# Overlapped projection blocks, paired additions on GpSimd and a C fetch per state in an eight-core hybrid layer

**Profiler page.** One profiled execution on the slowest core, in us unless ns is written; L12 is line 12 of the kernel. 1 busy time (PEld: TensorE's weight loads), 2 busy tenths in 40 slices (PEclk: granted clock), 3 DMA queues, 4 the chain that ended last, 5 costly groups with the idle time before them and its releaser, 6 DMA issues.

```text
span 3655.9 us, 40860 instructions; the slowest of 8 cores (3628.8 to 3655.9 us)
## 1 busy us (share of the span) xinstructions
PE 3066.2 (84%) x14288; PEld 1476.1 (40%) x14288; DVE 1372.4 (38%) x1925; ACT 1144.9 (31%) x1511; POOL 934.4 (26%) x622
## 2 busy tenths in 40 slices
PE   2576888688887689999997969774889999999899
PEld 1222333233364335455453433221744454555444
DVE  3555777577762221111111234557532111111122
ACT  1235777577732112222221113221221222222211
POOL 0014555455514441111113800000021111111173
PEclk9777999899966899999998989887679999999999
DMA  5059988788624468999995420000110589889663
GB/s 140 30 94 176 145 107 109 100 106 104 85 71 130 151 189 284 317 311 314 316 315 188 121 93 1 1 1 0 71 55 38 213 311 320 311 310 320 233 202 109
DMA packets 113717, 593.49 MB, mean 162 GB/s; under 512 B 10443, under 2 KB 34315, under 8 KB 92011
## 3 DMA queue, kind: packets, MB, share of 16 engines
q0 software_dynamic: 36896, 406.15, 42.6%
q1 hardware_dynamic: 52990, 172.61, 14.8%
q10 hardware_dynamic: 23632, 12.12, 1.4%
HBM read 557.95 MB, written 162.19 MB: 197 GB/s over the span
## 4 chain that ended last, share of the span: by engine, by line
PE 74%; DVE 8%; DMA 5%; issue 3%; ACT 3%; POOL 3%; another core or an unknown queue 2%; SPq 2%; DVEq 0%; ACTq 0%; POOLq 0%
PE psum L891 11%; PE psum L516 10%; PE psum L1069 9%; PE psum L1053 9%; PE psum L1041 9%; PE psum L907 6%; PE psum L1276 4%; PE psum L740 3%; POOL RING L678 2%; PE psum L1071 2%; PE psum L1055 2%; DMA CBT<-cmat 2%; PE psum L749 1%; PE psum L1300 1%
## 5 line engine op out<-in xcount | busy, mean ns | idle before, releaser
L891 PE MATMUL psum<-XNT,FWR 128*128 128x512 bf16 x2048 | 473.3, 395 | 111.6 <-DVE PRB L950 75.8
L678 POOL TENSOR_TENSOR RING<-RING,CBT 128x1024 f32<-128x1024 f32 x160 | 339.5, 2134 | 362.5 <-ACT RING L577 270.5
L516 PE MATMUL psum<-RING,DIAG 128*128 128x512 f32 x640 | 316.5, 626 | 106.2 <-POOL RING L678 105.5
L1086 ACT ACTIVATE HB<-psum,RT 128x256 bf16<-128x256 f32 x368 | 174.6, 474 | 609.6 <-PE psum L1041 601.3
L891 PEld LDWEIGHTS psum<-XNT,FWR 128*128 128x128 bf16 x2048 | 205.6, 101 | 376.0 <-issue 152.5
L1053 PE MATMUL psum<-FWR,XST 128*128 128x512 bf16 x1472 | 349.2, 380 | 0.0
L1069 PE MATMUL psum<-FWR,HB 128*128 128x512 bf16 x1472 | 349.2, 380 | 0.0
L616 DVE SCALAR_TENSOR_TENSOR RING<-psum,CF,RING 128x1024 f32<-128x1024 f32 x256 | 319.1, 1278 | 50.6 <-ACT RING L563 46.8
L1041 PE MATMUL psum<-XST,FWR 128*128 128x256 bf16 x2944 | 333.3, 274 | 3.3 <-DVE XST L1100 3.1
L1100 DVE COPY XST<-psum 128x1024 bf16<-128x1024 bf16 x92 | 59.2, 686 | 708.6 <-PE psum L1018 690.2
L969 POOL DMA_INDIRECT FWR<-w1b,RTI x46 | 43.5, 946 | 1081.9 <-DVE RT L837 581.4
(11 more groups left out here) (183 smaller groups left out, 3347.1 us busy)
## 6 DMA issues: line engine op xcount, KB each, us to landing
yd<-YS SPq DMA_DIRECT2D x92, 512.0 KB, 3.4
FWR<-swb SPq DMA_DIRECT2D x12, 2048.0 KB, 17.8
XSL<-xsd SPq DMA_DIRECT2D x46, 512.0 KB, 18.6
w1b<-fW POOLq DMA_DIRECT2D x8, 2048.0 KB, 24.9
w3b<-fW POOLq DMA_DIRECT2D x8, 2048.0 KB, 25.6
w2b<-fW POOLq DMA_DIRECT2D x8, 2048.0 KB, 23.6
WFB<-bW SPq DMA_DIRECT2D x32, 512.0 KB
swb<-fSw POOLq DMA_DIRECT2D x6, 2048.0 KB, 27.1
```

Of the source, the lines that this page charges most:

```text
L516: m = e.matmul(PS[0][:, j * 512:(j + 1) * 512], stationary, what[:, j * 512:(j + 1) * 512], start=first, stop=last)
L678: po.inc(e.tensor_tensor(r[:, :], r[:, :], CBT[:, i * 1024:(i + 1) * 1024], ALU.mult), "p", q)
L891: mm = e.matmul(bank(2 * m + ic % 2), w[m][:, kc * 1024 + ic * 128:kc * 1024 + (ic + 1) * 128], XNT[:, kc * 2048 + tc * 512:kc * 2048 + (t ...
L1086: ac.inc(e.activation(HB[t % 2][:, hc * TILE:(hc + 1) * TILE], bank(2 + hc % 2)[:, 0:TILE], AF.Silu, bias=RT[:, B1S + t * 8 + hc:B1S + t * ...
```

**Starting point.**

- time, median of three runs (lowest to highest): 3807.21 us (3655.41 to 3939.31)
- the profiled execution's own time; its span: 3657.48 us; 3655.9 us
- busy share of the span: PE 84%, DVE 38%, ACT 31%, POOL 26%
- projections (first block's `wl1` to the last DIAG store's end): 74.70 to 228.2 us
- scan (first C fetch to the last addition's end): 231.12 to 1030.1 us
- one column of the scan in steady state (`z` of one to `z` of the next): 734.62 to 780.25 us: 45.63 us
- ScalarE exponentials in the scan, lines 563 and 577: 256 each, 1135 and 1043 ns
- VectorE in the scan, lines 616 and 645: 256 of 1278 ns; 62 seen, of 1273 ns
- one addition on TensorE in the scan (4 matmul records, timeline): 1.88 to 1.98 us
- TensorE busy, 100 to 200 us and 800 to 900 us: 53.41 of 100 us; 89.52 of 100 us
- mean share of DMA engines busy, 800 to 900 us: 0.84

**Reference program.**

```python
lifted = tanh(relu(x @ Wl1 + bl1) @ Wl2 + bl2)
x_trans = relu(concat([x, lifted]) @ Wf1 + bf1) @ Wf2 + bf2
Bm, Cm = x_trans @ W2 + b2, x_trans @ W3 + b3        # 16 states each
delta = softplus(x_trans @ W1 + b1)
dA = exp(-celu(delta[..., None] * A))                # tokens x 1024 x 16
h_new = dA * h_prev + x_trans[..., None] * (delta[..., None] * Bm[..., None, :])
output = einsum('bln,bldn->bld', Cm, h_new)
```

**Patch.** Projections: the buffers for normalised rows go from five to eight; TensorE runs the front of block j+1 (`wl1`, `wl2`, `wf1`) between the pieces of block j's back; ScalarE takes over the two narrow copies of B and C, GpSimd the product B*C and the DIAG matrices; the bias rows move behind block 0's `wf2`; the loads are split and ordered anew, and three weight casts are issued in this stage. Scan: the two state lists change so that VectorE's states come in pairs; GpSimd adds each pair and TensorE adds the sum; the first term is added by VectorE when the column's sum is copied out; each state's C has its own load and semaphore; no cast is issued from the middle of column 6 to the end of column 7, and the last three are issued in the next stage.

```diff
-POOL_N = (1, 2, 4, 6, 7, 9, 10, 12, 14, 15)
-DVE_N = (0, 3, 5, 8, 11, 13)
+POOL_N = (2, 3, 4, 7, 8, 9, 12, 13, 14, 15)
+DVE_N = (0, 1, 5, 6, 10, 11)
...
         def a1_gpsimd(e):
...
+            for b in range(3):
+                cast_block(e, b)
...
+            e.wait_ge(ve.sem, ve.of("factors"))
+            for j in range(4):
+                diagonals(2 * j)
+                diagonals(2 * j + 1)
+                e.wait_ge(ac.sem, ac.of("cm", j))
...
+                po.inc(e.tensor_tensor(A_BC[:, :], A_BM[:, :], C16[:, j * 512:(j + 1) * 512], ALU.mult), "bc", j)
...
         def a1_tensor(e):
...
             transposes(0)
-            e.wait_ge(ld_ak.sem, ld_ak.of("all"))
+            e.wait_ge(ld_af.sem, ld_af.of("all"))
+            wl1(0)
+            for mc in range(NCK):
+                wl2(0, mc)
+            transposes(1)
+            wf1(0)
+            e.wait_ge(ld_a2.sem, ld_a2.of("all"))
             for j in range(4):
+                wf2(j, 0)
+                wf2(j, 1)
                 if j < 3:
-                    transposes(j + 1)
-                project(j)
+                    wl1(j + 1)
+                if j > 0:
+                    bcsum(j - 1)
+                for mc in range(NCK):
+                    if j < 3:
+                        wl2(j + 1, mc)
+                    if mc < 6:
+                        wf2(j, mc + 2)
+                narrow(j, "w2")
+                if j < 3:
+                    wf1(j + 1)
+                if j < 2:
+                    transposes(j + 2)
+                narrow(j, "w3")
+            bcsum(3)
...
         def a2_tensor(e):
...
-                e.wait_ge(po.sem, po.of("t1", k))
-                add(T1, ID32, True, False, "acc1", k)
-                e.wait_ge(ld_dg[k % 2].sem, ld_dg[k % 2].of(k))
                 for n in range(N16):
...
                         e.wait_ge(ve.sem, ve.of("p", q))
                         i = 6 * k + DVE_N.index(n) + 1
                         if i < 96:
                             spread(i // 6 * 16 + DVE_N[i % 6])
-                        add(RING[q % RING_A], ID32, False, n == N16 - 1, "acc", q)
+                        if DVE_N.index(n) % 2 == 1:
+                            e.wait_ge(po.sem, po.of("pair", q))
+                            add(RING[q % RING_A], ID32, n == 1, False, "acc", q)
...
         def a2_scalar(e):
...
                 if q >= RING_A:
-                    e.wait_ge(te.sem, te.of("acc", q - RING_A))
+
+                    if (q - RING_A) % 16 in DVE_N[0::2]:
+                        e.wait_ge(po.sem, po.of("pair", q - RING_A + 1))
+                    else:
+                        e.wait_ge(te.sem, te.of("acc", q - RING_A))
...
         def a2_vector(e):
...
-                ve.inc(e.tensor_copy(OT[:, :], PS[0][:, :]), "oc", k)
+                e.wait_ge(po.sem, po.of("t1", k))
+                ve.inc(e.tensor_tensor(OT[:, :], PS[0][:, :], T1[:, :], ALU.add), "oc", k)
...
-                if n == 12 and k < 15:
-                    first_term(k + 1)
+                if n == 1 and k > 0:
+                    first_term(k)
...
         def a2_gpsimd(e):
...
                 if n in POOL_N:
                     i = POOL_N.index(n)
-                    e.wait_ge(ld_cb[i // 5].sem, ld_cb[i // 5].of(k // NCK))
+                    if k % NCK == 0:
+                        e.wait_ge(ld_cb[i].sem, ld_cb[i].of(k // NCK))
...
+                elif DVE_N.index(n) % 2 == 1:
+
+                    e.wait_ge(ve.sem, ve.of("p", q))
+                    po.inc(e.tensor_tensor(r[:, :], r[:, :], RING[(q - 1) % RING_A][:, :], ALU.add), "pair", q)
                 if n == 10 and k < 15:
                     delta(k + 1)
-                if n == 13 and k < 15:
-                    first_term(k + 1)
-                if n % 8 == 0 and k < 15:
-                    cast_block(e, 2 * k + n // 8)
+                if n == 2 and k > 0:
+                    first_term(k)
+                if n % 8 == 0 and k != 7 and (k != 6 or n == 0) and b < 27:
+                    cast_block(e, b)
+                    b += 1
...
         def a2_sync(e):
...
-            broadcast_c(e, 0, 0)
-            broadcast_c(e, 0, 1)
+            for i in range(10):
+                broadcast_c(e, 0, i)
             for k in range(1, 16):
                 load_diagonals(k)
                 if k == 8:
                     e.wait_ge(st_c[1].sem, st_c[1].of(1))
-                    for g in range(2):
-
-                        e.wait_ge(po.sem, po.of("p", 16 * 7 + POOL_N[5 * g + 4]))
-                        broadcast_c(e, 1, g)
+                    for i in range(10):
+
+                        e.wait_ge(po.sem, po.of("p", 16 * 7 + POOL_N[i]))
+                        broadcast_c(e, 1, i)
```

More of the change, by code:

```diff
@@ L115, in build_once @@
         AFW = at("AFW", [128, 4352], BF16, offset=P)
-        A_XN = [at(f"A_XN{i}", [128, 1024], BF16, offset=P + 8704 + 2048 * i) for i in range(5)]
+        A_XN = [at(f"A_XN{i}", [128, 1024], BF16, offset=P + (8704 if i < 5 else 61440 - 10240) + 2048 * i)
+                for i in range(8)]
         A_XT = [at(f"A_XT{i}", [128, 4096], BF16, offset=P + 18944 + 8192 * i) for i in range(2)]
@@ L120, in build_once @@
         A_BM = at("A_BM", [16, 512], F32, offset=P + 55296)
+        A_BC = at("A_BC", [16, 512], F32, offset=P + 67584)
         ONE32 = at("ONE32", [128, 128], F32, offset=P + 57344)
@@ L173, in build_once @@
         ld_c = Sig(ctx, nc, "constants_loaded", values, 16)
+        ld_sel = Sig(ctx, nc, "selectors_loaded", values, 16)
         ld_x = [Sig(ctx, nc, f"x{j}_loaded", values, 16) for j in range(4)]
-        ld_ak = Sig(ctx, nc, "weights_a_loaded", values, 16)
+        ld_af = Sig(ctx, nc, "first_weights_a_loaded", values, 16)
+        ld_a2 = Sig(ctx, nc, "weights_a_f2_loaded", values, 16)
+        ld_a1 = Sig(ctx, nc, "weights_a_1_loaded", values, 16)
         ld_al = Sig(ctx, nc, "alpha_loaded", values, 16)
@@ L183, in build_once @@
         st_c = [Sig(ctx, nc, f"c{h}_stored", values, 16) for h in range(2)]
-        ld_cb = [Sig(ctx, nc, f"c_broadcast{g}", values, 16) for g in range(2)]
+        ld_cb = [Sig(ctx, nc, f"c_broadcast{i}", values, 16) for i in range(10)]
         ld_dg = [Sig(ctx, nc, f"diagonals{i}_loaded", values, 16) for i in range(2)]
@@ L267, in a1_sync @@
                                         in_=src), "x")
+                if j == 0:
+                    ld_c.inc(e.dma_start(out=CBF[:, :], in_=dr["c_b16"][:, :]))
+                    ld_c.inc(e.dma_start(out=CF[:, 0:C_IN], in_=dr["c_f32"][:, :]), "all")
+            ld_sel.inc(e.dma_start(out=SEL[:, :], in_=dr["c_sel"][:, :]), "all")
             ld_bi.inc(e.dma_start(out=BI[0:32, 0:128], in_=dr["bB"][:, :]))
@@ L270, in a1_sync, with store_diagonals @@
             ld_bi.inc(e.dma_start(out=BI[:, 256:384], in_=dr["fB23"][:, :]), "all")
+            def store_diagonals(dc):
+                e.wait_ge(po.sem, po.of("diag", dc))
+                st_dg[dc % 2].inc(e.dma_start(out=dr["dgd"][dc * 128:(dc + 1) * 128, :], in_=DIAG[dc % 2][:, :]), dc)
+            store_diagonals(0)
+            store_diagonals(1)
             e.wait_ge(ve.sem, ve.of("bias_rows", 3))
@@ L276, in a1_sync, with broadcast_c @@
                                       in_=BIS[3 + h][:, :]), "all" if h == 2 else h)
[L278 to L286, removed]
+            for dc in range(2, NCK):
+                store_diagonals(dc)
+        def broadcast_c(e, h, i):
+            src = bass.AP(dr["cmat"], POOL_N[i] * 2048 + h * 1024, [[0, 128], [1, 1024]])
+            ld_cb[i].inc(e.dma_start(out=CBT[:, i * 1024:(i + 1) * 1024], in_=src), h)
         def cast_block(e, b):
@@ L300, in a1_gpsimd, with diagonals @@
         def a1_gpsimd(e):
[L301 to L304, removed]
+            ld_af.inc(e.dma_start(out=AFW[:, :].rearrange("p (a b) -> p a b", b=1088),
+                                  in_=dr["aWf"][:, :].rearrange("p (a b) -> p a b", b=1088)), "all")
+            ld_a2.inc(e.dma_start(out=AK[:, 0:1024], in_=dr["aWk"][:, 0:1024]), "all")
+            ld_a1.inc(e.dma_start(out=AK[:, 1024:9216].rearrange("p (a b) -> p a b", b=1024),
+                                  in_=dr["aWk"][:, 1024:9216].rearrange("p (a b) -> p a b", b=1024)), "all")
+            for b in range(3):
+                cast_block(e, b)
+            def diagonals(dc):
+                if dc > 1:
+                    e.wait_ge(st_dg[dc % 2].sem, st_dg[dc % 2].of(dc - 2))
+                for i, n in enumerate(POOL_N):
+                    po.inc(e.tensor_scalar_mul(DIAG[dc % 2][:, i * 128:(i + 1) * 128], ID32, cf(C_STE + dc * 16 + n)),
+                           "diag", dc)
+            e.wait_ge(ve.sem, ve.of("factors"))
[4 more added lines that the diff above has]
+                if j > 0:
+                    e.wait_ge(te.sem, te.of("bcsum", j - 1))
+                po.inc(e.tensor_tensor(A_BC[:, :], A_BM[:, :], C16[:, j * 512:(j + 1) * 512], ALU.mult), "bc", j)
         def a1_stored(e):
```

(170 more changed lines are left out.)

11 lines of the change are left out of this document (2 added, 9 removed).

**Outcome.** Change in run time: +1.7%.

The change made the kernel slower: the ratio of its times to those of the kernel before is 1.0167 (95% interval 1.0142 to 1.0191). The profiled execution took 3714.71 us against 3657.48, its span is 3713.2 us against 3655.9. In some executions the cores of one die ran at a lower clock and took longer (the median of 3807.21 us in the table ahead holds such ones); ratios leave them out, and where a profile has such a die, the core that is read lies on the other one.

The account below looks back on a forecast made before the run. Projections were taken as bound by one dependency loop at a time, scan columns after the change as paced by ScalarE at 37.1 us plus its wait. Savings 65 + 40 + 50 + 48, about 203 us off 3655.9, gave 3450 us, range 3360 to 3600.

Parts of the forecast that it names:

- The column of the scan: Scan, steady state: four TensorE additions dropped, 7.5 us a column, of which only 3 come through; 16 x 3 = 48 us gained.
- `z` still follows addition 6, now behind a pair: Scan, TensorE: ScalarE's wait for the next column's VectorE result stays, 67.8 us over ten columns, limiting the gain to 3 us.
- The rival in the prediction: Scan: GpSimd order and ring make columns 52 us, casts keep C waits; about 3695 us; within 2% 0.06, no separate chance.
- The ring: Scan, in the rival: seven slots, first pair member held until the addition; with GpSimd's order, a column of 52 us.
- Projections: First stage: overlapped blocks, DIAG on GpSimd, 25 to 30 us a block and an earlier first block; about 65 us saved.
- C per state: Scan's start and half: a fetch per state and casts kept off the half give back 40 and 50 us.

**Why the prediction was wrong.**

The forecast was 3450 us, a gain of about 203 us; measured was a loss of 1.7%, with a span of 3713.2 us against 3655.9. The main cause is the pair sum on GpSimd, which adds two of VectorE's products so that TensorE adds one sum instead of two: with the pairs alone undone, all else as changed, the span was 3607.1 us and a column of the scan 47.7 us instead of 54.6. Sixteen columns of 6.9 us are 110 us. By steps, about 20 us were gained in the projections and 52 at the stops for C, and 16 x 8.4 = 134 us lost in the columns of the scan: 62 us lost, against 57.3 measured.

- **The column of the scan: forecast 3 us gained per column (48 us in all), measured 8.4 us lost (46.2 to 54.6).** This is the step that failed. I counted occupancy: TensorE loses four additions of 1.9 us, GpSimd goes from 27 to 34 us of work, ScalarE with 37.1 us sets the pace. But no engine set the pace after the change: TensorE was busy 70.63 us of 100, VectorE 61.88, ScalarE 62.84, GpSimd 63.48, and a column is a loop of dependences that closes in 54.5 us. On that loop a pair sum is a new stop: 2.36 us on GpSimd, which must wait for VectorE's second product, and then an addition on TensorE. The loop goes through all three. The additions saved were worth little: a kernel without pairs and with the old order of states, which still makes one addition less than the kernel before, took 45.9 us a column against 46.2. TensorE was then as busy as before (89.55 us of 100, 800 to 900 us, against 89.52), at a granted clock of 0.91 instead of 0.95; whether TensorE set the pace before the change stays open.
- **"`z` still follows addition 6, now behind a pair" (`z` is the first matmuls of the next column): seen, but taken as a wait that stays.** It grew, from 6.8 to 11.1 us of ScalarE's idle time per column. With `z` moved ahead of that pair, ScalarE's wait fell to 2.7 us, and the column only to 51.1 us. So about half of the pairs' 6.9 us was the place of `z`. The other half stayed while the chain ran from VectorE's products over the pair sums to bursts of additions, and through `z`'s own matmuls; these were not taken apart.
- **The rival in the prediction** said that GpSimd, in order, and a ring of seven would set a column at 52 us, and 3695 us in all. The size was nearly right, the reason in part. The ring was little of it: ScalarE waited only 20.0 us over nine columns for a free ring buffer. GpSimd's order fits the trace: its products waited for nothing (0.1 us of 500), and it stood 136.2 us of 500 ahead of the pair sums. No run gave the pair sums another place in that order, so what it costs stays open. C did not keep its waits.
- **The grouped order of the states**, which the pairs need, was not priced. With the pairs undone, the old order made a column 1.8 us shorter (47.7 to 45.9) and the span 26 us shorter (3607.1 to 3580.7). So the 8.4 us are 6.9 for the pairs and 1.8 for the order, less 0.3 by which the kernel without both beat the one before.
- **The clock.** Granted was 0.80 of full speed from 500 to 600 us, where it had been 0.97. An addition behind an idle stretch (681.34 to 685.09 us) took 3.75 us at 0.50, the lower of TensorE's two levels (1.2 GHz), and one at 672.15 us took 1.95 us at 1.00. The Trainium skill, TensorE: Matmul & The Clock Gate (Part 1), says that an idle array falls back to the lower level; this trace agrees. The clock looks like a cause, and raising it was no cure: with matmuls of zeros in the waits the clock was 0.95, a pair's addition ran at its old pace (661 ns per record instead of 1077), and a column still took 54.6 us. The zeros delayed other matmuls a little, so what the clock alone costs stays open.
- **Projections: forecast 65 us, measured 20 us at the first `z`.** The overlap itself did what was forecast and more: blocks follow each other in 22 to 24 us instead of 44. I had left out the three weight casts that the change issues at the head of the stage. They share the DMA engines with the tokens, and block 1's tokens were there only at 100 us. With the casts moved to the scan's end, z(0) started at 143.5 us instead of 202.6 (222.5 before the change), a gain of 79 us, and the span was 3658.7 us. Moved only behind the projections, they gave the whole 60 us back: the first loads of C took 87 us and GpSimd stood for 56.36 us.
- **C per state: forecast 90 us, measured about 52.** The waits are gone, as said. But I went by the lengths of the chain's pieces, 36.65, 37.51 and 34.31 us. At the half GpSimd waited 46.1 us for C, and the other engines went on working through part of that: from 600 to 700 us ScalarE was still busy 56.40 us, against 75.78 in the 100 us before. By the starts of `z`, z(1) to z(2) took 71.4 us before, 25 more than a column, and z(7) to z(10) (569.21 to 734.46 us) 165.3 us, 27 more than three columns. So the two stops were worth 25 + 27 us.

**What to carry to other kernels.**

Before work is moved from a busy engine to a less busy one, follow the chain of waits through one whole period: if the period is longer than the busy time of every engine, the moved operation counts with its length and its waits on the chain, not with its share of an engine. Here pair sums on a third engine shortened the busiest engine's list and lengthened a column by 6.9 us, from 47.7 to 54.6. Price every transfer that a change issues beside loads that something waits for, and take a wait's worth from the distance between marks that recur, not from the length of the wait. Leave out of such a distance the stretches that something else disturbs: one wait of 12.2 us made 14 columns of 45.9 us look like 46.7. A kernel without the pairs, in the old order and with the casts moved was not run.

**What the runs showed of the hardware.**

GpSimd's addition of two 128x1024 F32 tiles took 2.36 us and its product with a BF16 tile 2.13 us, where VectorE took 1.28 us for one operation of that size. The Trainium skill, GPSIMD Engine Reference (4.1 Engine selection), names VectorE for elementwise operations and GpSimd about twice as slow for two inputs; 2.36 / 1.28 = 1.8 is near it.

Three casts of a weight block, DRAM to DRAM, at the head of the program took 71 us to land (median), where the casts of the scan took 21, and put off the tokens' second load to 100 us; without them it was there by 43 us.
